# First convolution and gather tables of later images moved into the strips of the deformable convolution

## What was changed

- offsets zeroes the whole `columns` table, one 66 x 2112 block in each of its 64 strips; norm1 no longer zeroes its border.
- norm1 computes the group moments of all images, stores them, and makes the table of image 0 alone. h1 is no longer stored; deform1 reads x1 and normalizes in its copies.
- deform1 is walked in 64 slots of one deform strip each. A slot also does two strips of an ordinary convolution in Winograd form: w1 in the first 32 slots, w2 in the last 32, with the batch moments formed between. In the slots of images 0 to 6 it makes the table of the next image, 8 strips in 8 slots as `TABLE_STRIPS` says. The w2 convolution of before (nine products of 512 columns) is gone.
- Products of the convolutions now stand behind taps 5 and 8 on TensorE; the sums stand behind tap 7 and the next slot's tap 1 on VectorE.

```diff
 # offsets, GpSimd
+            pool.wait_ge(zero_s, 1)
             with pool.Fori(0, B * STRIPS // 2) as i:
                 for j in range(2):
                     st = 2 * i + j
+                    pool.dma_start(part[ds(st, 1)].rearrange("a p m -> (a p) m"), zeros[:]).then_inc(zero_st, 16)
...
 # norm1
-            with sp.Fori(0, B // 2) as i:
-                for j in range(2):
-                    n = 2 * i + j
...
-                    sp.dma_start(x1[:, j], d["x1"][ds(n, 1)].rearrange("a c n -> (a c) n")).then_inc(x_ld[j], 16)
+            for h in range(2):
+                half = slice(h * HW // 2, (h + 1) * HW // 2)
+                sp.dma_start(x1[:, half], d["x1"][0][:, half]).then_inc(x_ld, 16)
...
+            sp.dma_start(d["gn_affine"], affine[:].rearrange("p n k -> p (n k)")).then_inc(affine_st, 16)
...
 # deform1
+TABLE_STRIPS = ((0, 1), (2,), (3,), (4, 5), (6,), (7,), (), ())
...
+        def images(eng, slot, between=None):
+            with eng.Fori(0, B // 2) as n:
+                for s in range(STRIPS):
+                    slot(n, n, s, False, True)
+            if between is not None:
+                between()
+            with eng.Fori(0, B // 2 - 1) as m:
+                for s in range(STRIPS):
+                    slot(m + B // 2, m, s, True, True)
+            for s in range(STRIPS):
+                slot(B - 1, B // 2 - 1, s, True, False)
...
 # TensorE
+            def conv(ci, e, second):
+                pe.wait_ge(mixed_s, ci + 3)
+                pe.wait_ge(y_s, ci + 1)
+                wide = w2 if second else w1
+                for m, w in enumerate((wide[:, 0:3], w_plus[:, int(second)], w_minus[:, int(second)], wide[:, 6:9])):
+                    for x in range(3):
+                        ins = nc.tensor.matmul(ps_y[:, m], w[:, x], mixed[:, e, m, :, x:x + W],
+                                               start=(x == 0), stop=(x == 2))
+                ins.then_inc(y_ps, 1)
...
+                    if k:
+                        weigh(k - 1)
+                    if not last(s, tables):
                         if 1 <= k <= 3:
                             offsets(st + 1, 1 - j, k - 1)
                         if k == 4:
                             turn_offsets(st + 1)
-                        if 4 <= k <= 6:
-                            conv(st, j, k - 4)
-                    weigh(K - 1)
+                    if tables:
+                        if k == 3 and len(TABLE_STRIPS[s]) > 0:
+                            turn_table(n, TABLE_STRIPS[s][0])
+                        if k == 7 and len(TABLE_STRIPS[s]) > 1:
+                            turn_table(n, TABLE_STRIPS[s][1])
+                    if k == 5:
+                        conv(16 * n + 2 * s, 0, second)
+                    if k == 8:
+                        conv(16 * n + 2 * s + 1, 1, second)
+                weigh(K - 1)
...
 # ScalarE
+                for k in range(K):
+                    if k == 1 and s:
+                        evict(ci - 1, second)
+                    if k == 7:
+                        evict(ci, second)
+                    if k == 4 and len(strips) > 0:
+                        copy_table(n, strips[0])
+                    if k == 8 and len(strips) > 1:
+                        copy_table(n, strips[1])
+                    act.wait_ge(t_ps, K * st + k + 3)
+                    act.wait_ge(o_ps, K * st + k + 1)
+                    nc.scalar.activation(samp_t[:, (K * j + k) % 2], ps_t[:, (K * j + k) % 2], ACT.Copy).then_inc(t_read, 1)
+                    if not (last(s, tables) and k >= K - 2):
+                        first_corner(i, K * j + k + 2)
+                    if k == 0 and not last(s, tables):
+                        copy_taps(n + 1 if s == STRIPS - 1 else n, (s + 1) % STRIPS, STRIPS // 2 * n + (s + 1) // 2 + 1)
...
+                act.wait_ge(o_ps, K * (st + 1) + 2)
+                act.wait_ge(dcn_st[j], 16 * (i + 1))
+                nc.scalar.activation(dcn[:, j], ps_o[:], ACT.Identity, bias=b_d[:]).then_inc(dcn_s, 1)
...
 # VectorE
+                for k in range(K):
+                    tap(i, j, k)
+                    if k == 1 and s:
+                        combine(n, c, s - 1, 1, second)
+                    if k == 3:
+                        mix(ci, 0)
+                    if k == 5 and not last(s, tables):
+                        positions(st + 1, 1 - j, (s + 1) % STRIPS)
+                    if k == 6:
+                        mix(ci + 1, 1)
+                    if k == 7:
+                        combine(n, c, s, 0, second)
+                if s == STRIPS - 1:
+                    combine(n, c, s, 1, second)
```

More of the change, by code:

```diff
@@ L418, in phase_offsets @@
         row = sb("o_row", [1, 4])
+        zeros = sb("o_zeros", [TW, TW * TW * 2 * C // (TW * STRIPS)])
         ps_c = ctx.enter_context(nc.psum_tensor("o_ps_c", [HALF, 2, 4, SPX // 2], F32))
@@ L1265, in phase_norm1 @@
[L1265 to L1268, removed]
+        x1, flat = sb("n_x1", [C, HW]), sb("n_flat", [C, HW])
+        turned = sb("n_turned", [128, HW // 128, C])
         mv, avg = sb("n_mv", [C, B, 2]), sb("n_avg", [C, B, 2])
         square, sd = sb("n_square", [C, B]), sb("n_sd", [C, B])
-        affine, own = sb("n_affine", [C, B, 2]), sb("n_own", [C, 2, 2])
+        affine = sb("n_affine", [C, B, 2])
@@ L1285, in phase_norm1 @@
-        h1_st, table_st, y1_st = sem("n_h1_st"), sem("n_table_st"), sem("n_y1_st")
+        w_in, x_ld, v, spare = sem("n_w_in"), sem("n_x_ld"), sem("n_v"), sem("n_spare")
+        moments, avg_s, var_s, sd_s, affine_s = (sem("n_" + t) for t in ("moments", "avg_s", "var_s", "sd_s", "affine_s"))
+        flat_s, t_ps, t_read, table_st, affine_st = (sem("n_" + t) for t in ("flat_s", "t_ps", "t_read", "table_st", "affine_st"))
         block = ctx.enter_context(nc.Block())
@@ L1337, in _ @@
[L1337 to L1381, removed]
-                        if s + 2 < STRIPS:
-                            mix(st + 2, j, s + 2)
-                        dve.wait_ge(sums_s, st + 1)
-                        out = y1[:, j, s].rearrange("p (i t w) -> p t i w", t=2, w=W)
-                        own_rows = lambda t: t.rearrange("p (i w) -> p i w", w=W)
-                        nc.vector.tensor_tensor(out[:, 0], own_rows(even[:, b]), own_rows(ps_y[:, b, 2]), ALU.add)
-                        nc.vector.tensor_tensor(out[:, 1], own_rows(odd[:, b]), own_rows(ps_y[:, b, 2]), ALU.subtract).then_inc(y1_s, 1)
-                    def stats(s):
-                        st = STRIPS * n + s
-                        dve.wait_ge(y1_s, st + 3)
-                        dve.sem_inc(spare, 1)
-                        nc.vector.bn_stats(y1_stats[:, ds(st, 1)].rearrange("p a k -> p (a k)"), y1[:, j, s]).then_inc(stat_s, 1)
-                    mix(STRIPS * n, j, 0)
-                    mix(STRIPS * n + 1, j, 1)
-                    for s in range(STRIPS):
-                        combine(s)
-                        if s:
-                            stats(s - 1)
-                        if j == 0 and s == STRIPS // 2:
-                            normalize(1)
-                    stats(STRIPS - 1)
@@ L1434, in _ @@
+            for s in range(STRIPS):
+                pe.wait_ge(flat_s, s + 1)
+                if s >= 2:
+                    pe.wait_ge(t_read, s - 1)
+                for t in range(TILES):
+                    a = (TILES * s + t) * 128
+                    ins = nc.tensor.transpose(ps_t[:, s % 2, t * 128:(t + 1) * 128], flat[:, a:a + 128], ident[:])
+                ins.then_inc(t_ps, 1)
         @block.scalar
         def _(act):
-            act.sem_inc(x_read, 2)
-            act.sem_inc(t_read, 2)
@@ L1524, in phase_deform1 @@
         base = sb("f_base", [C, NST + 1])
+        gn = sb("f_gn", [C, B, 2])
+        zeros = sb("f_zeros", [C, 3, W])
         pos, whole, frac, rest = (sb("f_" + t, [C, 2, NPOS]) for t in ("pos", "whole", "frac", "rest"))
@@ L1559, in phase_deform1, with last, tables_before @@
         block = ctx.enter_context(nc.Block())
+        def images(eng, slot, between=None):
[5 more added lines that the diff above has]
+            with eng.Fori(0, B // 2 - 1) as m:
+                for s in range(STRIPS):
+                    slot(m + B // 2, m, s, True, True)
+            for s in range(STRIPS):
+                slot(B - 1, B // 2 - 1, s, True, False)
+        def last(s, tables):
+            return not tables and s == STRIPS - 1
+        def tables_before(s):
+            return sum(len(q) for q in TABLE_STRIPS[:s])
         @block.sync
@@ L1577, in _ @@
-            with sp.Fori(0, B) as n, sp.Fori(0, STRIPS // 2) as s2:
-                for j in range(2):
-                    st, s = STRIPS * n + 2 * s2 + j, 2 * s2 + j
-                    load(st, n, s, j)
-                    sp.wait_ge(y1_free, st + 1)
-                    sp.sem_inc(spare, 1)
-                    src = d["y1"][ds(n, 1), :, ds(ROWS * s, ROWS + 2)].rearrange("a c r w -> (a c) r w")
```

(218 more changed lines are left out.)

340 lines of the change are left out of this document (134 added, 206 removed).

## The computation

```python
x = x + L0(gn(x))                       # layer 0: modulated deformable convolution, not touched
h = gn(x)                               # groups of 4 channels, each image by itself
offset = conv3x3(h, w_off, b_off)       # 18 channels: (y, x) of 9 taps
d_out  = deform_conv3x3(h, offset, w_d, b_d)   # per tap 4 corners of h, bilinear, then 128x128
y1  = conv3x3(h, w1, b1)
out = relu(batchnorm(y1, g1, beta1))    # moments over all 8 images
out = batchnorm(conv3x3(out, w2, b2), g2, beta2)
x = x + relu(d_out + out)
```

## Where the time went without the edit

| | |
|---|---|
| median of 3 runs | 8424.68 us |
| profiled execution, own time | 8421.88 us |
| its span | 8420.2 us |
| PE, DVE, ACT, POOL busy over the span | 81%, 78%, 58%, 62% |
| 400 to 1000 us (offsets): PE, DVE, POOL busy of each 200 us; DMA share; granted clock | 200.0, 159.4, 19.6 us; 0.22; 1.00 |
| 6000 to 8000 us (deform1): PE, DVE, ACT, POOL busy of 2000 us; DMA share; granted clock | 1469.8, 1472.7, 907.3, 1527.0 us; 0.75; 0.84 |

### Profiler output for the unedited kernel

How to read it: one execution, slowest core, us unless ns; L and a number is a source line. 1 busy time by engine, 2 the same in 40 slices (tenths; PEclk the granted TensorE clock), 3 DMA queues, 4 the chain that set the end, 5 groups by cost and what they waited for, 6 DMA issues and landing times. The chain is left out here.

```text
span 8420.2 us, 204128 instructions
## 1 busy us (share of the span) xinstructions
PE 6818.4 (81%) x64497; PEld 4389.7 (52%) x64497; DVE 6545.9 (78%) x14322; ACT 4916.5 (58%) x9503; POOL 5257.6 (62%) x6384
## 2 busy tenths in 40 slices
PE   6799979999999999999999786777777777777770
PEld 2488867776777776777666674222222222222220
DVE  7677779998888898898889654777777777777773
ACT  3222288998888888898888421444444444444441
POOL 1100067777777777777777511777777777777770
PEclk8899989999999999999999897888888888888885
DMA  5422288887878788887878565777777777777778
GB/s 212 143 70 70 68 185 191 192 194 182 192 184 191 187 191 191 191 197 184 190 183 191 169 202 156 228 232 228 231 227 231 229 230 229 230 229 230 230 222 325
DMA packets 650014, 1650.43 MB, mean 196 GB/s; under 512 B 77197, under 2 KB 85471, under 8 KB 638815
## 3 DMA queue, kind: packets, MB, share of 16 engines
q1 hardware_dynamic: 404719, 819.38, 39.2%
q0 software_dynamic: 216688, 769.14, 30.0%
q10 hardware_dynamic: 27648, 50.34, 1.7%
HBM read 1425.35 MB, written 213.22 MB: 195 GB/s over the span
## 5 line engine op out<-in xcount | busy, mean ns | idle before, releaser
L1749 POOL DMA_INDIRECT f_got<-columns,f_index x2312 | 2273.5, 983 | 763.2 <-issue 748.0
L1826 DVE SCALAR_TENSOR_TENSOR f_samp<-f_got,f_wts,f_samp 128x128 f32<-128x128 f32 x6912 | 1973.2, 348 | 629.1 <-ACT f_samp L1683 426.1
L939 POOL TENSOR_TENSOR s_prodp<-s_prodp 128x384 f32<-128x384 f32 (+1 forms) x2048 | 1493.6, 729 | 690.2 <-DVE s_prodp L1188 463.5
L1016 PEld LDWEIGHTS s_ps_s<-s_fx,s_tent 64*128 64x128 f32 x24576 | 1573.7, 200 | 555.1 <-issue 306.8
L1016 PE MATMUL s_ps_s<-s_fx,s_tent 64*128 64x96 f32 x24576 | 1747.8, 292 | 124.6 <-issue 60.9
L1075 ACT ACTIVATE s_dist<-s_px,s_jcol 128x512 f32<-128x512 f32 x2304 | 1633.4, 709 | 43.2 <-issue 30.0
L1080 ACT ACTIVATE s_tent<-s_dist 128x512 f32<-128x512 f32 x2304 | 1429.5, 621 | 159.0 <-PE s_ps_s L1016 104.7
L1683 ACT ACTIVATE f_samp<-f_got,f_wts 128x128 f32<-128x128 f32 x2312 | 738.2, 390 | 1176.1 <-DMA f_got<-columns,f_index 1142.1
L1188 DVE TENSOR_TENSOR s_prod<-s_ps_s,s_roww 128x768 f32<-128x768 f32 x1280 | 1200.4, 949 | 183.2 <-PE s_ps_s L1016 167.1
L1201 DVE TENSOR_REDUCE s_samp<-s_prod 128x128 f32<-128x768 f32 x1280 | 1206.0, 943 | 0.0
L1188 DVE TENSOR_TENSOR s_prodp<-s_ps_s,s_roww 128x768 f32<-128x768 f32 x1024 | 972.5, 950 | 213.9 <-PE s_ps_s L1016 117.6
(11 more groups left out here) (211 smaller groups left out, 7540.4 us busy)
## 6 DMA issues: line engine op xcount, KB each, us to landing
s_px<-px_pos SPq DMA_DIRECT2D x1152, 512.0 KB, 6.6
f_got<-columns,f_index POOLq DMA_INDIRECT x2312, 3.8
columns<-n_turned POOLq DMA_DIRECT2D x32, 1024.0 KB, 19.6
o_win<-off SPq DMA_DIRECT2D x66, 330.0 KB, 3.0
f_win<-h SPq DMA_DIRECT2D x65, 330.0 KB, 5.5
s_fx<-fx SPq DMA_DIRECT2D x128, 160.0 KB, 7.2
f_y<-y SPq DMA_DIRECT2D x64, 320.0 KB, 4.5
ym_pos<-o_ym POOLq DMA_DIRECT2D x65, 288.0 KB, 2.4
```

What stands on the lines that cost most here:

```text
L939: nc.gpsimd.tensor_tensor(row(to, wide), row(to, wide), row(by, wide), ALU.add).then_inc(add_s, 1)
L1016: ins = nc.tensor.matmul(at(slice(0, C)), tent[own, l % TENTS, t * 128:(t + 1) * 128], fx[own, j, r0:r0 + count, g:g + CPG], start=True, s ...
L1749: pool.indirect_dma_start(got[:, g, t], None, table, bass.IndirectOffsetOnAxis(index[:, j, q:q + 1], 1)).then_inc(got_ld[g], 16)
L1826: ins = nc.vector.scalar_tensor_tensor(out, src, w, out, ALU.mult, ALU.add)
```

## Forecast, written ahead of the run

VectorE, TensorE and ScalarE waiting on each other, no longer GpSimd's gathers, were taken to bound the deform stage at 53 us a slot. 8425 - 410 + 445 = 8460 us, range 8290 to 8620.

## Measured

Change in run time: -0.31%.

The kernel after takes 8397.7 us in the median of 17 runs (8374.3 to 8431.4), against 8424.7 us (17 runs) before. The ratio is 0.9969, with a 95% interval of 0.9956 to 0.9983: 0.3% faster, where 8460 us was forecast. The profiled execution took 8420.81 us (span 8418.8 us), 23 us above its own median, so stages are compared here and not spans.

The account below looks back on a forecast made before the run.

Parts of the forecast that it names:

- a gain of 410 us in the normalization stage: Normalization stage: about 465 us long, of which one image's tables and the group means still need some 55; saves 410 us.
- a loss of 445 us in the deformable stage: Deform stage: 64 slots lose 6.6 us each, 425 us; the statistics wait and the longer start add 20.
- The mechanism: Deform stage: the odd strip's convolution behind tap 8 and its sum behind the next tap 1 make slots outlast the gathers.
- The first convolution and the tables leave norm1: a gain of 410 us.: Normalization stage: moments 15 us, one image's normalization and transposes 20, store 20 remain of about 465; saves 410 us.
- Zeroing in the offsets stage costs nothing.: Offsets stage: the zeros go where TensorE bounds and DMA is at 0.22 of the time; counted as nothing.
- VectorE's own work rises from 35 to 43 us a slot and would alone hide behind the gathers.: Deform stage: two convolutions, each with mix 1.5 us, sums 1.7, statistics 0.7, still fit within the gathers' 46.4 us.
- A slot becomes 53 us, bound by VectorE, TensorE and ScalarE and no longer by GpSimd.: Deform stage: 43 us of VectorE work, 8 idle and 2 more at the other mixes give 53 us a slot.
- The sum behind the next tap 1 is what makes VectorE idle.: Deform stage: tap 8's end to the odd sum's eviction takes 15 us; VectorE has two taps, 7 us; 8 idle.
- 64 slots lose 425 us, the start and the statistics 20 more.: Deform stage: 6.6 us lost in each slot, plus the halfway wait for statistics and a longer start; 445 us.
- The named way to the other side: Deform stage: each slot stays within 48 us behind the gathers, time about 8140 us; chance of faster 0.35.
- the ring: Deform stage: the loop of VectorE, TensorE and ScalarE, said to bound a slot at 53 us instead of GpSimd.

## Afterwards

### Why the prediction was wrong

Main cause of the outcome: the change took 435.5 us out of the normalization stage (471.8 to 36.3 us) and put 403.6 us into the deformable stage (3022.7 to 3426.3 us). That stage grew because the convolution moved there does not hide behind the gathers in the order it was given. A slot does two strips of the convolution, called even and odd here, and the odd one stands last. With only the odd strip's products moved behind the next tap 0 on TensorE, all work kept, the kernel took 8220.7 us instead of 8397.7, and the deformable stage 3241.5.

The forecast set a gain of 410 us in the normalization stage against a loss of 445 us in the deformable stage and came out 35 us slower. The mechanism held; what failed are the sizes of these two terms. The gain was put 25.5 us too small and the loss 41.4 us too large. The loss is the larger miss, and alone would have turned the forecast from +35 to -6 us. By stage:

- *The first convolution and the tables leave norm1: a gain of 410 us.* Under-sized. The rest of norm1 took 36.3 us and not the 55 estimated: 9.2 us to the first normalization (4759.4 to 4768.6; 15 were estimated), 11.3 for normalization and transposes, which ran beside each other in eight pieces (20 estimated), and some 16 until the next stage's first load (20 estimated). The stage of before was also 7 us longer than counted (471.8, not 465), since the next stage's first load at 5201.1 us ends it and not the table's landing.
- *Zeroing in the offsets stage costs nothing.* Held. Its work starts at 336.3 us before and 336.7 after, and ends at 1054 in both, while the DMA share rose from 0.22 to 0.40.
- *VectorE's own work rises from 35 to 43 us a slot and would alone hide behind the gathers.* It rises from 34.2 us busy to 39.8, so this term was 3 us too large. That it would hide held as far as the runs go: with products and sum both moved, the same work ran in slots of 44 to 49 us inside an image.
- *A slot becomes 53 us, bound by VectorE, TensorE and ScalarE and no longer by GpSimd.* Held, but the number came out partly by luck. The mean period is 52.57 us. The forecast was 43 us of work, 8 idle before the odd strip's sum and 2 elsewhere; measured were 39.8 of work, 10.1 idle before the sum and some 3 elsewhere. The way from the end of tap 8 to the end of the sum's eviction was put at 15 us and took 17.5 in one slot of the kernel after (5741.9 to 5759.4), with 6.9 us for the convolution, part of it at the lower clock, instead of 6.2 (the forecast's own 388 us over 64 are 6.1) and 2.5 for the tap copies instead of 2.0. The forecast also did not see the images' ends: periods inside an image are 51 to 52 us, the one before each of the seven boundaries between images is 53, and the one across it 56 to 62.
- *The sum behind the next tap 1 is what makes VectorE idle.* Half right. With the sum alone moved behind tap 3 the deformable stage became 54.5 us shorter; with the products alone moved behind the next tap 0, 184.8; with both, 258.9. The wait stands before the engine's next instruction, and moving that one mostly uncovered the next member of the same ring. What had to come earlier was the work behind the products: the last product, the next transposes and ScalarE's tap copies.
- *64 slots lose 425 us, the start and the statistics 20 more.* Over-sized, and the larger of the two misses: 6.19 us in 63 intervals are 390 us, the start and the end together 13. The start alone, from the stage's first load to the first finished strip, grew by 14 us. The wait for the statistics halfway does not show: the period that crosses it is 59.5 us, against 61.3 to 61.5 at the three images' ends before. 404 instead of 445.

The two errors, 26 us and 41 us, have the same sign. Against a net of +35 us they turned it to -32. The named way to the other side (slots of 48 us, 8140 us) did not come about: the ring did not close faster. With slots of 53 us forecast and 52.6 measured, the sign hung on the smaller terms. The chances said so in part (0.35 for faster), and the range of 8290 to 8620 us holds 8397.7.

The Trainium skill, Perfetto Trace Analysis, section Optimization Strategy, says that a kernel with several regimes may gain when these are interleaved. Here the interleaving as given gained 0.3%. The Trainium skill, PSUM — Partial Sum Buffer, section Engine vs sequencer instructions, says that matmuls start and complete in program order. The trace agrees: eight transposes of taps whose samples were complete by 5748.8 us started at 5752.3, behind the products that stood ahead of them.

What stays open: what bounds the rest. With both moves the mean period is 48.57 us, 2.2 above the gathers' 46.4. The two periods at an image's end (51.6 and 54.9 us in the mean), where the odd sum has to wait for its products right behind tap 8, make about three quarters of that excess. Moving the products over that boundary as well was not tried. Nor was the place of the sum's eviction on ScalarE, which stands behind 2.5 us of tap copies, or a run without the convolution's own loads and stores.

### What to carry to other kernels

Work moved into a stage with idle time is hidden only if its place in every engine's order is free; idle shares (here 26% on VectorE, 27% on TensorE) do not tell that. Here the engines form a ring: VectorE's tap feeds TensorE's transposes, these feed ScalarE, and ScalarE feeds a later tap. For each piece inserted, follow the ring once around, and put the piece behind whatever the next turn waits for, not in front of it. When two terms of 400 us oppose each other, measure both stages from mark to mark (first instruction of this stage to first instruction of the next): 8% of either term is as much as the net.

### What the runs showed of the hardware

In the slot of the kernel after that ends at 5752 us, the products of the odd (second) strip of the convolution ran slower than those of the even strip in the next slot. TensorE's granted clock over short windows (columns: us, busy us and count of PE, PEld, DVE, ACT, POOL, then granted clock, DMA share, GB/s):

```profile
5742.00:5747.00 5.00, 4.96 (x12) 3.48 (x13) 4.89 (x18) 1.76 (x5) 3.78 (x5) 0.50 0.93 277
5747.00:5752.00 5.00, 5.00 (x21) 4.11 (x21) 1.76 (x7) 0.00 (x0) 3.78 (x5) 0.92 1.00 361
...
5779.00:5784.40 5.40, 5.40 (x26) 4.46 (x25) 4.87 (x22) 1.92 (x5) 2.26 (x3) 1.00 0.86 241
```

Before the first window TensorE had idled 3.3 and 3.4 us between short bursts, waiting for VectorE's taps. It then ran at 0.50, the 1.2 GHz level, and the first six matmuls of the odd convolution took 2.77 us; the same six took 1.46 us in the even convolution at 1.00 (2.4 GHz). The whole took 6.9 us against 5.4, so 1.5 us of the ring's way in this slot are clock. The odd strip's products ran slower in every slot of this kernel, by different amounts: from the first start to the last end they took 5.4 to 7.1 us, 6.1 in the mean of 64, and the even strip's 5.3 in all but one. With the odd strip's products moved behind the next tap 0 the median of the odd strips was 5.4 us, so part of what that move gained is clock. The Trainium skill, TensorE: Matmul & The Clock Gate, section The HAM clock gate, describes an idle array that starts again at 1.2 GHz; these rows agree.

In the untouched sample stage the same code ended at moments up to 43 us apart over the six profiles, more than the 27 us that the change is worth.
